# One VectorE addition of the x products placed between two scalings of a weight piece

## The chip, the cores and the metric

The kernel runs on one core of a Trainium2 chip. The metric is the device time of one execution in microseconds (us), as the median over several runs. Its engines are TensorE (PE, with its weight loads shown apart as PEld), VectorE (DVE), ScalarE (ACT), GpSimd (POOL) and SyncE (SP, which here only starts transfers).

## What is computed

The reference is a recurrent layer, a quantised feed-forward block and a residual:

```
xW = x @ Wx + b                          # (2, 2048, 512) by (512, 512)
h_t = tanh(xW_t + h_(t-1) @ Wh)          # 2048 steps, two sequences
h  = relu(quant_linear(hs, w1, b1))      # 512 -> 2048, w1 rounded to int8 by rows
y  = x + quant_linear(h, w2, b2)         # 2048 -> 512, w2 rounded to int8 by rows
```

`quant_linear` rounds its input to 0..255 with one scale, and its weights to -128..127 with a scale for each output row. Before a row of weights can be used, its largest magnitude is found, the row is multiplied by the inverse scale, rounded, cut to the limits and stored as whole numbers in float16.

## The kernel before

**Stages.** The program computes xW first (up to 123 us of the span), then 32 steps of the recurrence over 128 columns at once (123 to 239 us), then a repair of the first steps, then the two layers of the feed-forward block. The change touches the first stage alone.

**The x products.** xW is computed in eight groups of 512 tokens, i = 0 to 7. Group 0 is a plain product (line 705). Groups 1 to 7 are done by quarters: seven half-size products p1 to p7 with sums of blocks of Wx and of x, each of eight matmuls of 128x256 float32 (`half_product`, line 615, matmuls on line 620), instead of eight quarters. TensorE's order for group i is written out on lines 762 to 770: p6(i), p1(i+1), p7(i), p5(i), p4(i), p2(i+1), p3(i). A counter n goes up by one for each product; from n = 15 on, each odd n has a step of a rough guess of the recurrence (16 small float16 matmuls, line 647) between the first and the last four matmuls of the product. p5(i) and p3(i) write the same bank of PSUM, bank 3. So p3(i) waits until VectorE has taken p5(i) out of it (line 755), and p5(i+1) until VectorE has taken p3(i) out (line 744). p2 has bank 2, and the others share banks 0 and 1, which ScalarE empties (line 1026).

**VectorE's additions.** Three additions for each group take a bank and add it to what ScalarE has kept of xW, all with line 1394: `add_00(i)` takes p2(i), `add_11(i)` takes p5(i), `add_01(i)` takes p3(i). Before `add_11(i)` VectorE waits for p5(i) and for ScalarE's copy after p7(i) (lines 1404 and 1405).

**VectorE's weight pieces.** Between the additions VectorE makes the whole numbers of w1 (pieces 0 to 3, each 128x2048 float32, as four rows of 512 for each partition) and of w2 (pieces 4 to 7). `begin(g)` waits for piece g to land, reduces it to its largest magnitudes (line 1338), computes scale and inverse (1340, 1342), and multiplies the piece by the inverse: four scalings of 128x512 for w1 (line 1345), one of 128x2048 for w2. `end(g)` cuts to the limits (1352), writes float16 (1354) and frees the piece's place, after which SyncE loads a later piece (line 472). For group i the order is: begin(i), add_11(i), end(i), add_00(i+1), add_01(i), in a loop over i = 2 to 5; groups 1, 6 and 7 have orders of their own.

**Beside it.** ScalarE keeps p1, p6, p7 and p4 with the bias, and computes the tanh of each guess step (1075) and lays the next step's xW in PSUM (1067). GpSimd makes the four sums of x for each group (lines 577 to 585), those of group i (for i over 2) after p4(i-2) has ended.

Of the kernel before, what the change touches and what calls it, by code (L numbers as in the profile page):

```python
# [49 lines left out]
GROUPS = NTOK // GTOK  # L50
# [115 lines left out]
def rnn_ffn_program(nc, xT, h0T, wx, wh, bT, w1, b1T, w2, b2T, ident, yT):  # L166
    with ExitStack() as ctx:
        def sb(name, shape, dt):
            return ctx.enter_context(nc.sbuf_tensor(name, shape, dt))
# [107 lines left out]
        w1_absmax = sb("w1_absmax", [P, FT], F32)  # L277
        w1_scale = sb("w1_scale", [P, FT], F32)
        w1_inv = sb("w1_inv", [P, FT], F32)
# [1041 lines left out]
        def _(dve):  # L1321
            def linked(ins, link, value):

                ins.then_inc(link, 1)
                dve.wait_ge(link, value)
# [3 lines left out]
            dve.sem_inc(w_in_free, 2)  # L1329
            W_LINKS = 6  # L1330

            def begin_integers(g, scales, inverses, absmax, first, n):

                par = g % 2
                dve.wait_ge(w_landed[par], g * 8 + (16 - 8 * par))
                src = w_in[:, par, :].rearrange("p (a d) -> p a d", a=n)
                cols = slice(first, first + n)
                linked(nc.vector.tensor_reduce(absmax[:, cols], src, AX_X, ALU.max,  # L1338
                                               apply_absolute_value=True), w_link, g * W_LINKS + 1)
                linked(nc.vector.tensor_scalar(scales[:, cols], absmax[:, cols], EPS, 1.0 / W_MAX,  # L1340
                                               ALU.max, ALU.mult), w_link, g * W_LINKS + 2)
                linked(nc.vector.reciprocal(inverses[:, cols], scales[:, cols]), w_link,
                       g * W_LINKS + 3)
                for a in range(n):
                    last = nc.vector.tensor_scalar(src[:, a, :], src[:, a, :],  # L1345
                                                   inverses[:, first + a:first + a + 1], ROUND,
                                                   ALU.mult, ALU.add)
                linked(last, w_link, g * W_LINKS + 4)

            def end_integers(g, ints):  # L1350
                flat = w_in[:, g % 2, :]
                linked(nc.vector.tensor_scalar(flat, flat, ROUND + W_MIN, ROUND + W_MAX,
                                               ALU.max, ALU.min), w_link, g * W_LINKS + 5)
                linked(nc.vector.tensor_scalar(ints, flat, ROUND, None, ALU.subtract), w_link,
                       g * W_LINKS + 6)
                dve.sem_inc(w_in_free, 1)

            def begin(g):
                if g < KT:
                    begin_integers(g, w1_scale, w1_inv, w1_absmax, 4 * g, 4)  # L1360
                else:
                    begin_integers(g, w2_scale, w2_inv, w2_absmax, g - KT, 1)

            def end(g):
                if g < KT:
                    end_integers(g, w1_ints[:, 4 * g:4 * g + 4, :].rearrange("p a d -> p (a d)"))
                else:
                    end_integers(g, w2_ints[:, g - KT, :])


            for k in range(KT):
# [8 lines left out]
                                    ALU.subtract).then_inc(wx_sums_ready, 1)  # L1380

            begin(0)
            end(0)

# [6 lines left out]
            def add_part(i, at, r, t, added):  # L1391

                kept = xw_part(i, r, t).rearrange("p s j c -> p j s c")
                nc.vector.tensor_tensor(kept, bank[:, at, :].rearrange("p (j s c) -> p j s c", j=2,  # L1394
                                                                       c=COLS),
                                        kept, ALU.add).then_inc(added, 1)

            def add_00(i):
                dve.wait_ge(product[2], i)
                dve.wait_ge(kept_p1, 2 * i)  # L1400
                add_part(i, SUM_BANK, 0, 0, added_00)

            def add_11(i):
                dve.wait_ge(product[5], i)
                dve.wait_ge(kept_p167, 2 * i)
                add_part(i, CROSS_BANK, 1, 1, added_11)

            def add_01(i):
                dve.wait_ge(product[3], i)
                dve.wait_ge(kept_p16, 2 * i)  # L1410
                add_part(i, CROSS_BANK, 0, 1, added_01)


            add_00(1)
            add_11(1)
            begin(1)
            add_00(2)
            add_01(1)
            end(1)
            for i in range(2, GROUPS - 2):  # L1420
                begin(i)
                add_11(i)
                end(i)
                add_00(i + 1)
                add_01(i)
# [5 lines left out]
            i = GROUPS - 2  # L1431
# [4 lines left out]
            i = GROUPS - 1  # L1436
# [409 lines left out]
```

## Time and profile before

| what | value |
|---|---|
| median of 3 runs | 487.46 us (487.34 to 488.05) |
| the profiled execution | 487.62 us, of which the span of instructions is 485.5 us |
| TensorE busy | 473.8 us, 98% of the span |
| VectorE busy | 300.8 us, 62% |
| ScalarE busy | 235.8 us, 49% |
| GpSimd busy | 94.8 us, 20% |
| granted TensorE clock | 1.000 over the span |

Starts are counted from the first instruction. In a timeline a row gives start, length, engine, line, operation and the number of instructions merged, and in brackets the time for which the engine sat idle before it and who ended that. The ends of matmuls are modelled, and a matmul's row overlaps the next one's; the spacing of starts is what was observed. Consecutive VectorE instructions without a wait between them overlap in their rows by some 0.08 us.

### The profile page before, as it was taken

What the parts mean: (1) busy time and instruction counts of PE and PEld (TensorE: products, weight loads), DVE (VectorE), ACT (ScalarE), POOL (GpSimd) and SP (SyncE); (2) the same over time, 40 slices, a digit from 0 to 9 for tenths busy, and PEclk for the clock granted to TensorE, in tenths of its full rate; (3) what the DMA queues carried; (4) which work ended last, traced back from release to release, by engine and by line L of the source; (5) the groups of instructions that cost most, each with busy time, mean ns of one, the idle gap of its engine ahead of it and who ended that gap; (6) DMA issues with size and microseconds to landing.
All of it is one profiled execution on the core that took longest, in us unless ns stands there. A gap on an engine that the chain in (4) does not pass through costs nothing.

```text
span 485.5 us, 8663 instructions
## 1 busy us (share of the span) xinstructions
PE 473.8 (98%) x3000; PEld 324.4 (67%) x3000; DVE 300.8 (62%) x491; ACT 235.8 (49%) x452; POOL 94.8 (20%) x69
## 2 busy tenths in 40 slices
PE   8998999999999999999989999999999999999996
PEld 3687888888999999999865444444443444444442
DVE  2799856368345454454688899978777443344442
ACT  0326454554233333232489888888865333333330
POOL 2843180300000000000000000000001355544344
PEclk9999999999999999999999999999999999999999
DMA  8974422200349000000000277700002389888882
GB/s 291 387 280 173 175 88 86 81 8 1 76 97 173 0 1 0 0 0 0 1 3 0 92 322 292 319 20 0 0 0 88 103 308 306 316 305 277 291 326 103
DMA packets 38168, 65.41 MB, mean 135 GB/s; under 512 B 19056, under 2 KB 19200, under 8 KB 34560
## 3 DMA queue, kind: packets, MB, share of 16 engines
q1 hardware_dynamic: 37472, 64.04, 38.2%
q10 hardware_dynamic: 576, 1.05, 0.7%
q8 instruction: 13, 0.21, 0.2%
q14 instruction: 11, 0.09, 0.1%
q0 software_dynamic: 96, 0.01, 0.0%
HBM read 39.93 MB, written 20.97 MB: 125 GB/s over the span
## 4 chain that ended last, share of the span: by engine, by line
PE 90%; DVE 6%; ACT 1%; issue 1%; DMA 1%; DVEq 0%; ACTq 0%
PE bank L958 22%; PE bank L823 21%; PE bank L620 14%; PE bank L657 12%; PE bank L663 12%; PE bank L647 3%; PE bank L705 3%; PE bank L683 1%; DVE arena L1345 1%; DVE w_absmax L1338 1%; DMA arena<-x_t 1%; ACT arena L1157 1%; DVE slot_max L1504 1%; DVE arena L1498 0%; ACT arena L1163 0%
## 5 line engine op out<-in xcount | busy, mean ns | idle before, releaser
L596 POOL TENSOR_SCALAR arena<-arena,bq 128x512 f32<-128x512 f32 x32 | 54.1, 1705 | 327.3 <-DVEq L1800 275.8
L823 PE MATMUL bank<-arena,w_words 128*128 128x512 f16 (+1 forms) x512 | 112.3, 379 | 0.0
L958 PE MATMUL bank<-arena,w2t 128*128 128x512 f16 x512 | 110.7, 379 | 0.5 <-DVE arena L1763 0.5
L1163 ACT ACTIVATE arena<-bank,bq,s_bits 128x512 f32<-128x512 f32 (+1 forms) x126 | 90.2, 767 | 21.1 <-PE bank L823 15.4
L958 PEld LDWEIGHTS bank<-arena,w2t 128*128 128x128 f16 x512 | 49.7, 98 | 61.5 <-DVE arena L1757 2.0
L823 PEld LDWEIGHTS bank<-arena,w_words 128*128 128x128 f16 x512 | 49.6, 98 | 57.9
L1716 DVE TENSOR_REDUCE hid_parts<-arena 128x1 f32<-128x1024 f32 x60 | 70.6, 1212 | 12.6 <-ACT arena L1163 12.3
L657 PE MATMUL bank<-arena 128*128 x512 | 63.5, 277 | 0.0
L663 PE MATMUL bank<-arena 128*128 x512 | 62.4, 275 | 0.0
L657 PEld LDWEIGHTS bank<-arena 128*128 128x128 f32 x512 | 59.7, 192 | 0.6 <-issue 0.4
L663 PEld LDWEIGHTS bank<-arena 128*128 128x128 f32 x512 | 59.7, 192 | 0.0
L1298 ACT ACTIVATE arena<-arena,s_hid_inv 128x1024 uint16 (+1 forms) x31 | 35.4, 1145 | 47.8 <-PE bank L958 47.2
L620 PE MATMUL bank<-arena,w_words 128*128 128x256 f32 x224 | 53.4, 383 | 1.2 <-DVE arena L1394 1.2
L1763 DVE TENSOR_SCALAR arena<-arena,s_hid_inv 128x1024 uint16 (+1 forms) x31 | 25.1, 811 | 39.9 <-PE bank L958 39.7
L1453 DVE TENSOR_TENSOR bank<-bank,arena 128x128 f32<-128x128 f32 x80 | 24.0, 300 | 35.7 <-PE bank L663 26.9
L1131 ACT ACTIVATE arena<-bank 128x128 f32 (+1 forms) x80 | 22.3, 278 | 49.0 <-DVE bank L1453 46.4
L620 PEld LDWEIGHTS bank<-arena,w_words 128*128 128x128 f32 x224 | 41.5, 190 | 6.7 <-DVE arena L1394 1.6
L620 PE MATMUL bank<-arena 128*128 128x256 f32 x168 | 40.2, 381 | 0.0
L1026 ACT ACTIVATE arena<-bank,b_sb 128x256 f32<-128x256 f32 x56 | 23.4, 468 | 29.9 <-PE bank L620 29.9
L620 PEld LDWEIGHTS bank<-arena 128*128 128x128 f32 x168 | 31.3, 190 | 4.4 <-issue 0.4
L1394 DVE TENSOR_TENSOR arena<-bank,arena 128x512 f32<-128x512 f32 x21 | 14.3, 690 | 27.0 <-PE bank L620 26.5
L1757 DVE SCALAR_TENSOR_TENSOR arena<-bank,s_bits,arena 128x512 f32<-128x512 f32 x25 | 17.3, 746 | 22.0 <-PE bank L958 21.8
(110 smaller groups left out, 358.7 us busy)
## 6 DMA issues: line engine op xcount, KB each, us to landing
spill<-arena SPq DMA_DIRECT2D x12, 1024.0 KB, 3.9
arena<-spill SPq DMA_DIRECT2D x12, 1024.0 KB, 8.6
arena<-w SPq DMA_DIRECT2D x8, 1024.0 KB, 5.1
arena<-x_t SPq DMA_DIRECT2D x32, 256.0 KB, 3.7
y_t<-arena SPq DMA_DIRECT2D x32, 256.0 KB, 2.3
arena<-x_t SPq DMA_DIRECT2D x7, 1024.0 KB, 8.5
arena<-x_t ACTq DMA_DIRECT2D x4, 256.0 KB, 5.8
arena<-wx SPq DMA_DIRECT2D x4, 256.0 KB, 5.3
```

Of the source, the lines that this page charges most:

```text
L596: nc.gpsimd.tensor_scalar(xb[:, d], xb[:, d], bq2[:, d:d + 1], None, ALU.add).then_inc(xb_ready, 1)
L620: mm = nc.tensor.matmul(bank[:, at, j * HALF:(j + 1) * HALF], weights[:, k, j * P:(j + 1) * P], x_half[:, k, :], start=(first and j == 0 a ...
L657: nc.tensor.matmul(bank[:, at + j, 0:COLS], wh_sb[:, k, j * P:(j + 1) * P], state(k), start=(k == 0), stop=False)
L663: mm = nc.tensor.matmul(bank[:, at + j, 0:COLS], wh_sb[:, k, j * P:(j + 1) * P], state(k), start=False, stop=(k == KT - 1))
L823: return nc.tensor.matmul(bank[:, at, :], w1t[:, k, f * P:(f + 1) * P], states_in[:, k, :], start=(k == 0), stop=(k == KT - 1))
L958: return nc.tensor.matmul(bank[:, 4 + d, :], w2t[:, f, d * P:(d + 1) * P], hq[:, f % HQ_RING, :], start=(f == 0), stop=(f == FT - 1))
L1026: nc.scalar.activation(out[:, :, j, :], bank[:, chain_bank(i), j * HALF:(j + 1) * HALF].rearrange("p (s c) -> p s c", c=COLS), ACT.Identit ...
L1163: return nc.scalar.activation(out[:, cols], bank[:, at, cols], ACT.Identity, bias=bq1[:, f:f + 1], scale=s1_bits[:, f:f + 1])
L1298: made = nc.scalar.activation(hidden[:, f % HQ_RING:f % HQ_RING + 2, :], src, ACT.Relu, scale=s_hid_inv[:, 0:1])
L1453: nc.vector.tensor_tensor(z, z, xw[:, s, j, :], ALU.add).then_inc(sum_ready, 1)
L1716: nc.vector.tensor_reduce(hid_parts[:, columns:columns + 1], source, AX_XY, ALU.max).then_inc(kept_seen, 1)
L1763: nc.vector.tensor_scalar(hidden[:, f % HQ_RING:f % HQ_RING + 2, :], source, s_hid_inv[:, :], 0.0, ALU.mult, ALU.max).then_inc(own_ready, 1)
```

## The change

`begin` and `begin_integers` get an optional call that is made after half of the scalings, and group 2 is taken out of the loop, with `add_11(2)` as that call. For piece 2, the third of w1, VectorE's order becomes scaling, scaling, add_11(2), scaling, scaling, in place of four scalings and then add_11(2). What follows is in the old order, and no instruction is added or taken away.

```diff
-            def begin_integers(g, scales, inverses, absmax, first, n):
+            def begin_integers(g, scales, inverses, absmax, first, n, halfway=None):
...
                 for a in range(n):
+                    if halfway is not None and a == n // 2:
+                        halfway()
                     last = nc.vector.tensor_scalar(src[:, a, :], src[:, a, :],
                                                    inverses[:, first + a:first + a + 1], ROUND,
                                                    ALU.mult, ALU.add)
...
-            def begin(g):
+            def begin(g, halfway=None):
                 if g < KT:
-                    begin_integers(g, w1_scale, w1_inv, w1_absmax, 4 * g, 4)
+                    begin_integers(g, w1_scale, w1_inv, w1_absmax, 4 * g, 4, halfway)
...
             end(1)
-            for i in range(2, GROUPS - 2):
+            begin(2, halfway=lambda: add_11(2))
+            end(2)
+            add_00(3)
+            add_01(2)
+            for i in range(3, GROUPS - 2):
                 begin(i)
                 add_11(i)
                 end(i)
```

## Rows read from the trace of the kernel before

**Rows 1.** The page's chain that ended last, by engine and by line.
```profile
PE 90%; DVE 6%; ACT 1%; issue 1%; DMA 1%; DVEq 0%; ACTq 0%
```

**Rows 2.** Waits of TensorE's matmuls from 48 us to the end: total, times, longest.
```profile
PE bank L683 <- DVE arena L1498: 1.5, 4, 0.7
PE bank L620 <- DVE arena L1394: 1.2, 1, 1.2
```

**Rows 3.** The chain in order of time (start, us, what): before the pause, and its last matmuls of the recurrence.
```profile
44.26 3.32 DVE arena L1345 x3
47.60 0.70 DVE arena L1394
...
237.11 1.80 PE bank L663 x16
```

**Rows 4.** Timeline of TensorE, 40 to 58 us.
```profile
40.77 1.04 PE L647 MATMUL bank<-arena 128*128 128x126 f16 x16
41.65 1.08 PE L620 MATMUL bank<-arena,w_words 128*128 128x256 f32 x4
...
45.16 1.04 PE L647 MATMUL bank<-arena 128*128 128x126 f16 x16
46.04 1.08 PE L620 MATMUL bank<-arena 128*128 128x256 f32 x4
48.34 2.86 PE L620 MATMUL bank<-arena,w_words 128*128 128x256 f32 x12 [1.23 <-DVE arena L1394]
51.04 1.04 PE L647 MATMUL bank<-arena 128*128 128x126 f16 x16
...
55.43 1.04 PE L647 MATMUL bank<-arena 128*128 128x126 f16 x16
56.31 2.81 PE L620 MATMUL bank<-arena,w_words 128*128 128x256 f32 x12
```

**Rows 5.** Waits from 48 to 128 us: weight loads of TensorE.
```profile
PEld bank L620 <- DVE arena L1394: 1.6, 1, 1.6
```

**Rows 6.** Timeline of VectorE from 43.8 us: the first two scalings, the third, the fourth.
```profile
43.86 0.88 DVE L1345 TENSOR_SCALAR arena<-arena,w_inv 128x512 f32<-128x512 f32 x2
...
44.66 1.50 DVE L1345 TENSOR_SCALAR arena<-arena,w_inv 128x512 f32<-128x512 f32 x1
...
46.08 1.49 DVE L1345 TENSOR_SCALAR arena<-arena,w_inv 128x512 f32<-128x512 f32 x1
```

**Rows 7.** Timeline of ScalarE: a copy after p7(2), and the guess step laid before 48 us.
```profile
40.10 0.84 ACT L1026 ACTIVATE arena<-bank,b_sb 128x256 f32<-128x256 f32 x2 [0.70 <-PE bank L620]
...
46.65 0.59 ACT L1067 ACTIVATE bank<-arena 128x504 f32<-128x504 f32 x1
```

**Rows 8.** Timeline of GpSimd: the four sums of x for group 4.
```profile
44.60 1.27 POOL L577 TENSOR_TENSOR arena<-arena 128x512 f32<-128x512 f32 x1 [8.03 <-PE bank L620]
45.95 1.33 POOL L580 TENSOR_TENSOR arena<-arena 128x512 f32<-128x512 f32 x1
47.24 1.44 POOL L582 TENSOR_TENSOR arena<-arena 128x512 f32<-128x512 f32 x1
48.77 2.13 POOL L585 TENSOR_TENSOR arena<-arena 128x512 f32<-128x512 f32 x1
```

**Rows 9.** Timeline of VectorE after the addition of 47.60 us.
```profile
48.21 1.56 DVE L1352 TENSOR_SCALAR arena<-arena 128x2048 f32<-128x2048 f32 x1
49.80 2.17 DVE L1354 TENSOR_SCALAR w2t<-arena 128x2048 f16<-128x2048 f32 x1
52.19 1.29 DVE L1394 TENSOR_TENSOR arena<-bank,arena 128x512 f32<-128x512 f32 x2 [0.21 <-DVE w2t L1354]
...
56.13 1.68 DVE L1345 TENSOR_SCALAR arena<-arena,w_inv 128x512 f32<-128x512 f32 x4
59.21 0.69 DVE L1394 TENSOR_TENSOR arena<-bank,arena 128x512 f32<-128x512 f32 x1 [1.41 <-PE bank L620]
```

**Rows 10.** Timeline of VectorE, 110 to 121 us.
```profile
110.11 0.69 DVE L1394 TENSOR_TENSOR arena<-bank,arena 128x512 f32<-128x512 f32 x1 [3.64 <-PE bank L620]
...
117.37 0.69 DVE L1394 TENSOR_TENSOR arena<-bank,arena 128x512 f32<-128x512 f32 x1
```

**Rows 11.** Busy time of TensorE by stretch: us, PE busy (instructions), granted clock, DMA share, GB/s.
```profile
48.00:123.00 75.00, 74.66 (x544) 1.00 0.20 72
123.00:240.00 117.00, 116.30 (x1030) 1.00 0.19 36
```

## The prediction, made before the change was run

> **What bounds the kernel now.** I read the page's chain of work that ended last first: nine tenths of it is TensorE [rows 1]. So only what moves TensorE's start times can move the end, and of an addition on VectorE the only thing to ask is whether TensorE stands still for it. The list of TensorE's waits from 48 us on answers that: in the x products there is one pause, 1.2 us before a matmul of line 620, ended by the addition of line 1394; the other waits of any size are in the repair after 239 us [rows 2]. The timeline places it: twelve matmuls start at 48.34 us after 1.23 us idle [rows 4]. By the written order these are p3(2), with the first half of p6(3), and what p3(2) waits for is add_11(2). The chain in order of time shows the same pause from the other side: it runs through the scalings of line 1345 from 44.26 us, then the addition at 47.60 us, then back to TensorE, where it stays until the last matmuls of the recurrence at 237.11 us [rows 3]. From 48 to 123 us TensorE is busy 74.66 of 75.00 us, and then 116.30 of 117.00 us, at a granted clock of 1.00, its 2.4 GHz level [rows 11].
>
> **The change, step by step.** Four scalings and one addition change their order; nothing is added, removed or issued to a queue, and no transfer is moved past another. What is moved is add_11(2) with its two waits.
>
> Could the addition run earlier? It needs p5(2) and ScalarE's copy after p7(2). The last four matmuls of p5(2) start at 41.65 us and their row ends at 42.73 [rows 4]; the copy ends at 40.10 + 0.84 = 40.94 us [rows 7]. The second scaling ends at 43.86 + 0.88 = 44.74 us [rows 6]. Both waits have been met 2.0 us before VectorE arrives, so nothing queues behind them.
>
> When does it end? It starts 0.03 us after the second scaling, as it did after the fourth (46.08 + 1.49 = 47.57, start 47.60 [rows 3, 6]), so at 44.77, and takes 0.70 us: it ended at 48.30, and now at 45.47 us. It ran at that length beside a sum of GpSimd (47.24 to 48.68 us [rows 8]), so GpSimd's sum at 44.60 us should not lengthen it. The worst case is that GpSimd's first sum catches the second scaling: that then ends like the third does now, at 44.66 + 1.50 = 46.16, and the addition at 46.89 us.
>
> When does TensorE want it? The guess step of line 647 is a regular mark. From 40.77 to 45.16 us are 4.39 us, and each such period holds 16 big matmuls and one guess step; from 45.16 to 51.04 us are 5.88 us with the same work [rows 4]. Without the pause the next guess step starts at 49.55 us, 5.88 - 4.39 = **1.49 us** earlier. The last matmuls of p2(3) start at 46.04 us, and by the spacing of the same four at 45.16 minus 46.04 and 40.77 minus 41.65 (0.88 us) p3(2) would start at about 46.9 us. The addition's 45.47 us is 1.4 us ahead of that, and even the worst case, 46.89 us, is just in time. I take 1.49 us, by the spacing of starts. The other reading is the idle row, 1.23 us; it leaves out that weight loads stood still for 1.6 us [rows 5] and had to come ahead of the first matmul again. So 1.23 is the low end of the gain and 1.6 the high end. The Trainium skill ("TensorE: Matmul & The Clock Gate", Architectural detail) says that TensorE pulls weight loads ahead of matmuls in flight; by that rule a wait costs the lost pull-ahead as well, and the sum would be nearer 1.49 than 1.23, which the two rows here bear out.
>
> What does it cost VectorE? The same five instructions have to end before line 1352. Third and fourth scaling take 1.50 and 1.49 us against 0.44 for each of the first two and 0.42 in the next piece [rows 6, 9]. Each ends 0.29 us after a sum of GpSimd (45.87 and 47.28 us [rows 8]), and no other instruction there is stretched so. It looks as if a scaling waits until GpSimd's current sum is over and then runs its own 0.3 to 0.4 us. Then the third scaling, asking at 45.4 instead of 44.66 us, still ends at 46.16, the fourth at 47.57, and the addition has used time in which VectorE only waited. If instead the slowness belongs to the scaling, the order alone changes and line 1352 starts at 48.21 us as before. By either, line 1354 still ends at 49.80 + 2.17 = 51.97 us [rows 9], and this edit costs nothing. The Trainium skill ("SBUF — State Buffer", Who interferes with whom) has VectorE and GpSimd share one port pair, held for a whole instruction, with the loser blocked; by that rule the third scaling shrinks to about 0.8 us, and without it stays near 1.5. The upper bound is that VectorE loses every turn to GpSimd: four sums of 1.44 us from 44.60 end at 50.4, then 0.4 + 0.4 + 1.22 + 1.23 = 3.3 us give 53.7, 1.7 us late (1.22 and 1.23 being line 1352 and 1354 at 1.56 and 2.17 less their stretch, estimated from four times the 0.3 us of a quarter).
>
> Who would notice? Next on VectorE come add_00(3) and add_01(2), ended at 52.19 + 1.29 = 53.48 us [rows 9]. add_01(2) is wanted by p5(3), whose first matmul is the fifth of the twelve at 56.31, so at 57.2 us [rows 4], and 55.7 us after the change: 2.2 us of cover, more than the 1.7 above. add_11(3) now waits 1.41 us for TensorE at 59.21 [rows 9]; with TensorE 1.49 us earlier it starts when the scalings are done, at 56.13 + 1.68 = 57.81 us, and p3(3), a whole p4 and p2 later, is far off. The guess step that moves to 49.55 us had its xW laid by 46.65 + 0.59 = 47.24 us [rows 7].
>
> And later? VectorE has one stretch before 123 us in which it runs without waiting for TensorE, from 110.11 on, with the addition at 117.37 us [rows 10]; its start is an addition that waited 3.64 us for TensorE, so it moves along. Sum: **-1.49 us**. On the profiled execution 487.62 (span 485.5, 2.1 outside) becomes 486.13; the median of the runs stands 0.16 lower, so 487.46 - 1.49 = 485.97, **486.0 us**, 0.31% faster.
>
> **The rivals.** *The gain is given back later.* TensorE comes 1.49 us early to something that it does not pace, a load of x or w or the turning of weights. For it: the stage moves much data. Against it: TensorE has no DMA among its waits after 48 us, and the recurrence is 99% busy [rows 2, 11]. Time: anything between 486.0 and 487.46, with half given back 486.7. Chance 0.07.
>
> *Slower, by turns lost to GpSimd.* The shift of the third scaling by 0.7 us makes it, the fourth and lines 1352 and 1354 each miss one turn more, 4 x 1.3 = 5.2 us. Then add_01(2) ends at 58.7 against 55.7 us, TensorE stands 3.0 us before p5(3), and net of 1.49 the time is 487.46 + 1.5 = 489.0. It decides from 2.2 us of delay on, and beats the gain from 2.2 + 1.49 = 3.7 us. For it: all four are stretched today beside GpSimd. Against it: GpSimd has four sums and no more, so 1.7 us is the most. Chance 0.03.
>
> *The wait does not go.* If p3(2) in truth waited for something other than the addition, the time stays 487.46. The 0.04 us between the addition's end and the matmul speaks against it [rows 3, 4]. Chance 0.02.
>
> **The numbers.** The forecast has 0.88. Its own range is a gain of 1.23 to 1.6 us against runs of 487.34 to 488.05: 487.34 - 1.6 = 485.7 and 488.05 - 1.23 = 486.8; with the spread of another set of runs I give 485.5 to 486.8, which also takes in half of the first rival. About 0.2%, 0.97 us, is what a measurement of this kernel can tell from no change. Faster than that: the forecast and a little of the first rival, 0.89. Within: the rest of it and the third, 0.08. Slower: 0.03.
>
> **What the profile would show.** Right: no idle before p3(2), its first matmul at 46.9 us; guess steps every 4.39 us from 40.77 on; the addition at 44.8, 0.69 us long; line 1354 ended by 52.0 us; every later mark, the recurrence's last matmuls at 237.11 among them, 1.5 us earlier. Wrong: a new idle entry for line 620 or 657 after 48 us, or line 1354 ended after 54.2 us.

## The result and the profile after

The changed kernel takes 486.58 us (median of 19 runs, 485.77 to 487.75), the kernel before 488.05 us (19 runs beside them, 487.07 to 488.95). The ratio is 0.9973, with a 95% interval of 0.9966 to 0.998: 1.3 us faster, between 1.0 and 1.7; the two medians are 1.47 us apart. The forecast was 486.0 us, and a gain of 1.49. It counted from 487.46 us, the median of three runs, and the kernel before stands 0.6 us higher in these 19, so the total came out 0.6 us over the forecast.

From line 1345 on, line numbers of the changed kernel are higher by 2 or more: the scalings are line 1347, the two lines that end a piece 1354 and 1356, the additions 1396. TensorE's timeline of the changed kernel, in the stretch of [rows 4]:

```profile
41.32 1.04 PE L647 MATMUL bank<-arena 128*128 128x126 f16 x16
...
45.71 1.04 PE L647 MATMUL bank<-arena 128*128 128x126 f16 x16
46.59 1.08 PE L620 MATMUL bank<-arena 128*128 128x256 f32 x4
47.51 2.75 PE L620 MATMUL bank<-arena,w_words 128*128 128x256 f32 x12
50.10 1.04 PE L647 MATMUL bank<-arena 128*128 128x126 f16 x16
```

The whole execution starts its products a little later here: the guess step that stood at 40.77 us stands at 41.32. So absolute times have 0.55 us to take off. The steps are now 4.39 us apart both times, where [rows 4] has 4.39 and 5.88, and the twelve matmuls that begin with p3(2) have no idle time in brackets. From 41.32 to 50.10 are 8.78 us against 10.27 before: 1.49 us gone.

VectorE's timeline, with the same 0.55 us to take off; the first and the last two scalings are each merged into a row:

```profile
44.41 0.88 DVE L1347 TENSOR_SCALAR arena<-arena,w_inv 128x512 f32<-128x512 f32 x2
45.20 0.68 DVE L1396 TENSOR_TENSOR arena<-bank,arena 128x512 f32<-128x512 f32 x1
45.80 2.32 DVE L1347 TENSOR_SCALAR arena<-arena,w_inv 128x512 f32<-128x512 f32 x2
48.16 2.17 DVE L1354 TENSOR_SCALAR arena<-arena 128x2048 f32<-128x2048 f32 x1
50.36 2.17 DVE L1356 TENSOR_SCALAR w2t<-arena 128x2048 f16<-128x2048 f32 x1
...
58.39 0.69 DVE L1396 TENSOR_TENSOR arena<-bank,arena 128x512 f32<-128x512 f32 x1
```

```profile
45.80 0.91 DVE L1347 TENSOR_SCALAR arena<-arena,w_inv 128x512 f32<-128x512 f32 x1
46.63 1.49 DVE L1347 TENSOR_SCALAR arena<-arena,w_inv 128x512 f32<-128x512 f32 x1
```

The third scaling, in the second fence, is 0.91 us long instead of 1.50 [rows 6] and ends at 46.71, or 46.16 before the shift: the very time at which it ended before. The fourth is 1.49 us long as it was. The first of the two lines that end the piece, which was line 1352 and is now 1354, starts 0.6 us earlier and takes 2.17 us instead of 1.56 [rows 9]. It ends at 50.33, less 0.55 is 49.78 us, where it ended at 49.77: only its wait is longer. The second ends at 50.36 + 2.17 = 52.53, less 0.55 is 51.98 us; it was 51.97. The addition has filled time in which VectorE used to stand still. The last row is add_11(3), which waited 1.41 us for TensorE before [rows 9] and does not wait now.

GpSimd's four sums in the same execution explain the lengths:

```profile
45.15 1.27 POOL L577 TENSOR_TENSOR arena<-arena 128x512 f32<-128x512 f32 x1 [8.03 <-PE bank L620]
46.50 1.33 POOL L580 TENSOR_TENSOR arena<-arena 128x512 f32<-128x512 f32 x1
47.80 1.45 POOL L582 TENSOR_TENSOR arena<-arena 128x512 f32<-128x512 f32 x1
49.33 2.13 POOL L585 TENSOR_TENSOR arena<-arena 128x512 f32<-128x512 f32 x1
```

The first ends at 46.42 us and the third scaling 0.29 us later, the second at 47.83 and the fourth scaling 0.29 us later. The two longer lines do the same: the third sum ends at 49.25 us and line 1354 1.08 us later, the fourth at 51.46 and line 1356 1.07 us later; alone each takes 1.22 or 1.23 us. [rows 8, 9] have the same gaps, 1.09 and 1.07 us.

The list of TensorE's waits from 48 us on has lost its entry for line 620 [rows 2] and has a new one:

```profile
PE bank L683 <- DVE arena L1504: 1.5, 4, 0.7
PE bank L823 <- issue: 0.4, 1, 0.4
```

The page's chain says the same by shares; VectorE's has gone from 6% [rows 1] to 3%:

```profile
PE 93%; DVE 3%; ACT 1%; DMA 1%; issue 1%; DVEq 0%; ACTq 0%
```

This profiled execution took 487.11 us (span 485.2) against 487.62 (485.5), so it shows only 0.5 of the 1.49 us. The chain in order of time tells where the rest is:

```profile
4.88 14.58 PE bank L705 x32
...
239.07 1.14 DVE slot_max L1496
...
272.45 0.40 issue
```

Before, the first row reads 4.91 and 13.99, and the second starts at 240.00 us. The products of group 0 ended at 19.46 instead of 18.90 us, 0.56 us later. The trace places that in the first few of their 32 matmuls. Before, the fourth instruction loading their weights starts at 5.87 us, now at 6.42 us, and from there on they are 0.43 us apart in both; the one ahead of it took 0.32 us instead of 0.19. The waits for loads of x and Wx are no longer than before (0.4 and 1.2 us against 0.4 and 1.3), and the granted clock reads 1.00, so why this stage is slower isn't shown. It scatters between executions, as the repeats below show. From the end of group 0's products to the reduction after the recurrence are 219.61 us instead of 221.10: the whole 1.49. Behind it a pause of 0.40 us without a releaser takes some back: from that reduction to the end of the span are 246.1 us instead of 245.5. Neither touches what was edited; the experiments come back to the second.

### The profile page after: what moved, and what is told of

It reads as the page before. It is cut to its first block, busy times and chain, and to the rows that moved or that the text cites. A ratio compares the mean times of both kernels' runs of the same rounds, so it can differ in the third digit from the quotient of the medians.

```text
span 485.2 us, 8663 instructions
## 1 busy us (share of the span) xinstructions
PE 474.3 (98%) x3000; PEld 324.7 (67%) x3000; DVE 300.5 (62%) x491; ACT 235.5 (49%) x452; POOL 94.8 (20%) x69
## 4 chain that ended last, share of the span: by engine, by line
PE 93%; DVE 3%; ACT 1%; DMA 1%; issue 1%; DVEq 0%; ACTq 0%
PE bank L958 22%; PE bank L823 21%; PE bank L620 18%; PE bank L657 12%; PE bank L663 12%; PE bank L647 3%; PE bank L705 3%; PE bank L683 1%; DMA arena<-x_t 1%; ACT arena L1157 1%; DVE slot_max L1510 1%; DVE arena L1504 0%; ACT arena L1163 0%; DVE late_max L1731 0%; ACT bank L1150 0%
```

## Experiments

The theory: the gain is the pause before p3(2), nothing else; the pause was there because GpSimd's sums stretched VectorE's scalings; and VectorE has 2.2 us of cover behind it. The measure that parts it from the scatter of the start is the time from the end of group 0's products to the reduction that follows the recurrence, the **stage time**: 221.10 us before, 219.61 after. A ratio is to runs of the kernel before beside the experiment's. By whole runs the expectations of tenths were not all met: e1_first and e6_both came out 1.0 us under those runs of the kernel before, e3_sums_wait 2.0 and e4_delay1 1.7. With five to ten runs each, and runs of one kernel some 2 us apart, such differences can't be told from scatter; the stage times can be told apart.

**The addition ahead of all scalings** (e1_first).

```diff
-                    if halfway is not None and a == n // 2:
+                    if halfway is not None and a == 0:
```

> add_11(2) ahead of all four scalings. Theory (the gain is the pause before p3(2), and any place early enough gives it whole): no pause, guess steps evenly 4.39 us apart, time as the changed kernel, 1.3 to 1.6 us under before. The port reading of the scalings: the later start costs VectorE one turn beside GpSimd, line 1356 ends up to 1 us later after the scalings began than in the changed kernel, and TensorE does not notice. Rival (the gain hangs on the exact place between the second and third scaling): less than 0.8 us.

Measured: 487.01 us, ratio 0.9974 (0.9959 to 0.9988), stage time 239.08 - 19.46 = 219.62 us. VectorE's rows:

```profile
44.41 0.69 DVE L1396 TENSOR_TENSOR arena<-bank,arena 128x512 f32<-128x512 f32 x1
45.02 4.70 DVE L1347 TENSOR_SCALAR arena<-arena,w_inv 128x512 f32<-128x512 f32 x4
49.75 2.17 DVE L1354 TENSOR_SCALAR arena<-arena 128x2048 f32<-128x2048 f32 x1
51.96 1.23 DVE L1356 TENSOR_SCALAR w2t<-arena 128x2048 f16<-128x2048 f32 x1
```

Only the first scaling ran before GpSimd's sums, so three instead of two met one. The first line behind them ends 1.6 us later than in the changed kernel, but the second finds no sum left and takes 1.23 us instead of 2.17. The piece ends at 53.19 us, 0.66 later than in the changed kernel, and TensorE does not notice. The exact place is not what brings the gain, and the one chosen costs VectorE nothing where this one costs it a turn.

**The addition after the third scaling** (e2_third).

```diff
-                    if halfway is not None and a == n // 2:
+                    if halfway is not None and a == 3:
```

> add_11(2) between the third and fourth scaling. Theory: the third scaling still ends beside GpSimd's first sum, the addition 2.9 us after the first scaling began plus or minus 0.2, which is just when TensorE wants it: pause at most 0.1 us, time 1.3 to 1.6 us under before. Rival (TensorE needs the addition well ahead, as its weight load must be started too): a pause of 0.2 to 0.5 us stays and the gain is 1.0 to 1.2 us.

Measured: 486.64 us, ratio 0.9969 (0.9955 to 0.9982), stage time 239.11 - 19.50 = 219.61 us. Rows of VectorE, then of TensorE:

```profile
44.46 2.30 DVE L1347 TENSOR_SCALAR arena<-arena,w_inv 128x512 f32<-128x512 f32 x3
46.68 0.68 DVE L1396 TENSOR_TENSOR arena<-bank,arena 128x512 f32<-128x512 f32 x1
47.28 0.90 DVE L1347 TENSOR_SCALAR arena<-arena,w_inv 128x512 f32<-128x512 f32 x1
```

```profile
46.63 1.08 PE L620 MATMUL bank<-arena 128*128 128x256 f32 x4
47.55 2.75 PE L620 MATMUL bank<-arena,w_words 128*128 128x256 f32 x12
50.14 0.27 PE L647 MATMUL bank<-arena 128*128 128x126 f16 x2
```

The addition ends at 47.36 us, and p3(2) starts 0.19 us later, 0.92 us after the four matmuls ahead of it, as in the changed kernel. A lead of 0.19 us is enough; the rival, that weight loads need more, falls.

**GpSimd's sums put off** (e3_sums_wait), in the kernel before, with the addition in its old place after four scalings.

```diff
                 if i == GROUPS - 1:
                     pool.wait_ge(product[3], 1)
+                if i == 4:
+                    pool.wait_ge(added_11, 2)
```

> The kernel before, with GpSimd's sums of group 4 waiting until add_11(2) has ended. If the scalings were long because GpSimd's sums ran beside them: four scalings in 1.7 us instead of 3.7, the addition ends 2.0 us earlier, no pause, and 1.3 to 1.6 us under before without moving the addition. If the length of the scalings has another cause: 3.7 us as before, the pause stays, and the time is that of before within 0.2%.

Measured: 486.04 us, ratio 0.9957 (0.9944 to 0.9971), stage time 238.41 - 18.80 = 219.61 us. The two lines that were put in move later line numbers by 2. VectorE's rows, then GpSimd's:

```profile
43.75 1.67 DVE L1347 TENSOR_SCALAR arena<-arena,w_inv 128x512 f32<-128x512 f32 x4
45.46 0.69 DVE L1396 TENSOR_TENSOR arena<-bank,arena 128x512 f32<-128x512 f32 x1
46.07 1.22 DVE L1354 TENSOR_SCALAR arena<-arena 128x2048 f32<-128x2048 f32 x1
```

```profile
46.32 2.08 POOL L579 TENSOR_TENSOR arena<-arena 128x512 f32<-128x512 f32 x1 [9.85 <-DVE arena L1396]
48.48 2.13 POOL L582 TENSOR_TENSOR arena<-arena 128x512 f32<-128x512 f32 x1
```

Four scalings take 1.67 us instead of 3.7, and the pause is gone without moving the addition. So the scalings were long because of the sums beside them. The sums now start while VectorE's line 1354 runs, and it is GpSimd that is held: 2.08 us for a sum of 1.27. Line 1354 has its 1.22 us.

**One more reduction behind the piece** (e4_delay1), to measure the cover.

```diff
             end(2)
+            nc.vector.tensor_reduce(late_max[:, 0:1], wh_sb[:, :, :], AX_XY, ALU.max)
             add_00(3)
```

> The changed kernel with one more reduction of wh (2.28 us) on VectorE before add_00(3) and add_01(2). The forecast's cover of 2.2 us before p5(3): a pause of 0 to 0.3 us, and the time is the changed kernel's within 0.3 us, still 1 us or more under before. Rival (VectorE's time after the addition is on the path): 2.3 us slower than the changed kernel, 0.8 over before.

Measured: 486.29 us, ratio 0.9958 (0.9945 to 0.997), stage time 239.51 - 19.83 = 219.68 us, 0.07 over the changed kernel. TensorE's rows:

```profile
54.87 1.04 PE L647 MATMUL bank<-arena 128*128 128x126 f16 x16
55.75 2.84 PE L620 MATMUL bank<-arena,w_words 128*128 128x256 f32 x12
58.43 1.03 PE L620 MATMUL bank<-arena 128*128 128x256 f32 x4
59.29 1.04 PE L647 MATMUL bank<-arena 128*128 128x126 f16 x16
```

add_01(2) came 2.12 us later, counted from the end of line 1356 (3.63 against 1.51 us), and the guess steps are 4.42 us apart instead of 4.39. That is the edge: the cover is 2.1 us.

**Two more reductions** (e5_delay2 and, the same kernel, e5_again).

```diff
             end(2)
+            nc.vector.tensor_reduce(late_max[:, 0:1], wh_sb[:, :, :], AX_XY, ALU.max)
+            nc.vector.tensor_reduce(late_max[:, 1:2], wh_sb[:, :, :], AX_XY, ALU.max)
             add_00(3)
```

> The changed kernel with two more reductions (4.56 us) at that place. Cover of 2.2 us: a pause of 2.3 to 2.6 us before p5(3), so 0.8 to 1.2 us over the kernel before. Rival (more cover than that): no pause, time as the changed kernel.

> The kernel with two more reductions once more, since in its first profile the granted clock fell to half for 3.4 us behind the pause, which made the wait before p5(3) and the slower matmuls hard to part. Cover of 2.2 to 2.3 us: if the clock stays at full level here, the guess step before the pause and the next one stand 4.39 + 1.9 to 2.2 us apart. If the clock falls again, some 3.6 us more than 4.39, as the first time.

Measured: 488.95 us in twelve runs, ratio 1.0018 (1.0009 to 1.0028), 0.9 us over the kernel before; e5_again took 489.94 us. TensorE's rows in e5_again:

```profile
55.09 1.04 PE L647 MATMUL bank<-arena 128*128 128x126 f16 x16
55.97 1.08 PE L620 MATMUL bank<-arena,w_words 128*128 128x256 f32 x4
59.02 1.99 PE L620 MATMUL bank<-arena,w_words 128*128 128x256 f32 x8 [1.97 <-DVE arena L1396]
60.85 1.03 PE L620 MATMUL bank<-arena 128*128 128x256 f32 x4
61.71 1.04 PE L647 MATMUL bank<-arena 128*128 128x126 f16 x16
```

The steps are 6.62 us apart, 2.23 more than 4.39, just above the 1.9 to 2.2 expected and below the 2.3 to 2.6 of the first expectation, for an idle row of 1.97 us: again 0.26 us more than the row says, as at p3(2) (1.49 for 1.23). add_01(2) came 4.3 us late, so the cover was 2.1 us (4.3 - 2.23). The stage time, 241.89 - 20.05 = 221.84 us, is 0.74 over the kernel before and 2.23 over the changed one. Here the second half of the slower rival's mechanism runs: VectorE late behind the piece, and TensorE standing before p5(3). From the cover of 2.1 and the gain of 1.49, the gain is eaten from 3.6 us of delay on.

**The addition moved in the next group too** (e6_both).

```diff
-            for i in range(3, GROUPS - 2):
+            begin(3, halfway=lambda: add_11(3))
+            end(3)
+            add_00(4)
+            add_01(3)
+            for i in range(4, GROUPS - 2):
```

> The changed kernel with add_11(3) too between the second and third scaling of its piece. Theory: TensorE does not wait for add_11(3) anyway, so no gain: the time of the changed kernel within 0.3 us. VectorE waits in the middle of the piece for p5(3), some 1 us, and line 1356 of that piece ends up to 1.5 us later, unseen by TensorE. Rival (VectorE's later work is close to the path): slower than the changed kernel by up to 1 us.

Measured: 487.03 us, ratio 0.9977 (0.9966 to 0.9988); stage time 238.78 - 19.15 = 219.63 us. VectorE waits for TensorE in the middle of the piece, 0.64 us where some 1 was expected, and the piece ends 0.7 us later (61.91 us, 42.76 after the end of group 0's products, against 61.56 and 42.03 in after_again):

```profile
56.39 0.89 DVE L1347 TENSOR_SCALAR arena<-arena,w_inv 128x512 f32<-128x512 f32 x2
57.91 0.69 DVE L1396 TENSOR_TENSOR arena<-bank,arena 128x512 f32<-128x512 f32 x1 [0.64 <-PE bank L620]
58.51 0.87 DVE L1347 TENSOR_SCALAR arena<-arena,w_inv 128x512 f32<-128x512 f32 x2
```

There was no pause of TensorE to take away in group 3, and nothing is gained.

**Both kernels again** (before_again, before_third, before_fourth; after_again, after_third), for the stage time and for the pause near 272 us.

> The kernel before, profiled once more. Every theory: a pause of 1.2 us before p3(2) and guess steps 5.88 us apart there; what differs from the first profile (start of the first stage, pauses without a releaser) is scatter of the execution and not of the change.

> The kernel before, a third profile: the pause before p3(2) again and guess steps 5.88 us apart. On the pause without a releaser in the first layer's products near 272 us: if it is scatter, it is found in some profiles of this kernel too; if only kernels without the pause before p3(2) have it, not.

> The kernel before, a fourth profile, for the same question: the pause of 0.4 to 0.7 us without a releaser near 272 us is there in some profiles of it if it is scatter.

> The changed kernel once more. Theory: no pause before p3(2), 1.3 to 1.6 us under before, and the pause of 0.4 us without a releaser in the first layer's products is not there again, or is there in some runs of the kernel before as well. Rival (that pause comes from the change): it is there again at the same place.

> The changed kernel, a third profile: no pause before p3(2), even guess steps. The pause near 272 us was there in one of its two profiles so far; either outcome is possible, and a place other than 28 matmuls into that run of line 823 would speak against one fixed cause.

Measured: 487.55, 488.25 and 488.07 us for the kernel before, 486.52 us for after_third; after_again 486.26 us in five runs, ratio 0.9962 (0.9949 to 0.9975). The stage time is 221.10 us in all four profiles of the kernel before, and 219.60 or 219.61 in all three of the changed one. The end of group 0's products scatters in these seven, from 18.90 to 19.57 us in the kernel before and from 19.46 to 19.56 in the changed one, and that goes straight into the total. Seven can't say whether the changed kernel is late there more often; e5_delay2 and e6_both, which are the same up to there, ended them at 18.84 and 19.15 us.

The pause without a releaser is in none of four profiles of the kernel before. Of the other ten it is in five: once in three of the changed kernel, in e1_first, e2_third and e3_sums_wait, and in one of the two with two reductions (0.74 us), where TensorE stands still earlier on as it does in the kernel before. In all five it comes after the same 28 matmuls of line 823. So it isn't tied to the x products running without a pause, and the same program has it in one execution and not in the next. Whether it is as frequent in the kernel before, four profiles cannot say. It stays open; it would be a few tenths of a microsecond of the 1.49.

## Why the prediction was right

**The bound.** TensorE's start times set the end, and one pause of 1.23 us before p3(2) was in them: in every profile without it and without an added delay the stage is 1.47 to 1.50 us shorter.

**The size.** Taken from the spacing of guess steps, 1.49 us, and not from the idle row, 1.23. The stage time gives 1.49 to the hundredth. The interval of the whole runs, 1.0 to 1.7 us, holds both, so it is the profiles that decide. The recurrence's last matmuls, forecast 1.5 us earlier, start at 236.18 us instead of 237.11, which is 1.49 with the 0.56 us of the later start. In e5_again a wait costs 0.26 us more than its idle row too. The Trainium skill's pull-ahead of weight loads ("TensorE: Matmul & The Clock Gate", Architectural detail) fits that surplus, but no run here took the weight loads apart from it.

**The addition's own time.** It was to end at 45.47 us; it ended at 45.88 less 0.55, so 45.33. The prediction put its start 0.03 us after the second scaling's row ends; it came 0.09 us before, with the overlap that [rows 6] show between other instructions. It was unharmed by GpSimd's sum beside it (0.68 us).

**VectorE's bill.** By the reading that a scaling waits for GpSimd's current sum and then runs its own 0.3 to 0.4 us, the third scaling was to end at 46.16 and the piece at 51.97 us; 46.16 and 51.98 were measured, and e3_sums_wait shows the cause from the other side. The prediction's remark that nothing else there is stretched so was wrong: the two lines that end the piece are, by the same gaps after a sum. The Trainium skill's port pair that is held for a whole instruction ("SBUF — State Buffer", Who interferes with whom) was to shrink the third scaling to 0.8 us; it took 0.91. In e1_first and e3_sums_wait it is GpSimd that is held, its first sum taking 1.46 and 2.08 us instead of 1.27, which agrees with what that section also says: whoever starts first has it.

**The cover.** 2.2 us before p5(3) were forecast, and 2.1 measured by two sizes of delay. The rival "slower, by turns lost to GpSimd" failed at its first step: in the changed kernel no turn is lost. Where one was, in e1_first, it cost 0.66 us in all and not 1.3 for each of four instructions. Its second step, TensorE standing before p5(3) when VectorE is late by more than the cover, is what e5_delay2 shows with an artificial delay.

**Given back later.** In the profiled execution some 0.5 us came back after the recurrence, through the pause near 272 us. The forecast's sum had no such term, and its first rival thought of a load or the turning of weights, neither of which the profile names there. after_again and after_third have no pause there.

## What to carry to other kernels

Look for the one place where the bounding engine stands still, ask which instruction ends the pause, and move that instruction ahead of independent work on its own engine; where that work is itself waiting for another engine, as the scalings here for GpSimd's sums, the moved instruction can cost its engine nothing. Measure the worth of a pause by the spacing of a repeating mark on both sides of it, not by the idle row, which was 0.26 us too small twice. And measure a change of 0.3% by the length of the stage that it touches: it repeated to 0.01 us in the profiles of each of the two kernels, where whole runs scattered by 2. It does so only while the granted clock stays the same, as the last section shows.

## What was not expected

In the first profile of e5_delay2 TensorE's granted clock went from full level, 2.4 GHz, down to half, 1.2 GHz, 1.3 us after TensorE had begun again at the end of the 1.97 us pause, and stayed there for 3.4 us (us, PE busy, granted clock, DMA share, GB/s):

```profile
54.00:56.00 2.00, 1.84 (x21) 1.00 0.99 418
56.00:58.00 2.00, 0.19 (x1) 1.00 1.01 389
58.00:60.00 2.00, 2.00 (x8) 0.76 0.47 180
60.00:62.00 2.00, 2.00 (x6) 0.50 0.00 0
62.00:64.00 2.00, 2.00 (x22) 0.89 0.00 0
```

In e5_again the same program had the same 1.97 us pause and 1.00 in each of these stretches. The fall cost 1.68 us: the stage time was 242.36 - 18.84 = 223.52 us against 221.84. Of the twelve timed runs two have a mean clock under 0.998. So a pause of 2 us was followed in one of two profiles by a loss of nearly its own length; what decides whether it is isn't shown. The 1.2 us pause of the kernel before did not do this in any of four profiles.
